# One of eight half items weighed by C in ScalarE's copies between two turns on TensorE, with the softplus work re-placed

**Profiler page.** The page is one execution under the profiler, slowest core; times in us unless marked ns, Lnnn a source line. Parts: engine busy times, 40 slices in busy tenths (PEclk is TensorE's granted clock), DMA queues, the critical chain, the costliest instruction groups (busy, mean ns, idle before and its releaser), DMA issues. The chain is left out here.

```text
span 27775.6 us, 602000 instructions
## 1 busy us (share of the span) xinstructions
PE 26549.1 (96%) x242880; PEld 20092.9 (72%) x242880; DVE 25760.6 (93%) x24446; ACT 19518.1 (70%) x38384; POOL 23393.2 (84%) x10688
## 2 busy tenths in 40 slices
PE   9999999998999999999899999999989999999998
PEld 6776775775777677577577767768857776775785
DVE  8998998997899899899789989989978998998997
ACT  6776775775677677577567767757756776775775
POOL 7996995994799699599479969959948996995994
PEclk9999999999999999999999999999999999999999
DMA  3332332331333233233133323323313332332331
GB/s 109 105 102 84 108 105 85 108 111 54 100 105 104 84 107 106 84 108 111 53 100 106 105 84 105 108 83 108 111 53 102 106 103 84 105 108 85 108 110 54
DMA packets 3556218, 2683.33 MB, mean 97 GB/s; under 512 B 3255588, under 2 KB 3258876, under 8 KB 3294920
## 3 DMA queue, kind: packets, MB, share of 16 engines
q1 hardware_dynamic: 481544, 2622.33, 26.2%
q10 hardware_dynamic: 3071872, 22.20, 6.3%
HBM read 2545.73 MB, written 111.15 MB: 96 GB/s over the span
## 5 line engine op out<-in xcount | busy, mean ns | idle before, releaser
L1069 POOL TENSOR_TENSOR regB<-regB,regA 128x1024 f32<-128x1024 f32 x9216 | 21493.1, 2375 | 524.6 <-ACT carry L929 496.3
L1032 DVE TENSOR_TENSOR_SCAN regB<-regB,carry,ps 128x512 f32<-128x512 f32 x16128 | 19033.4, 1256 | 74.6 <-PE ps L817 67.5
L940 ACT ACTIVATE regB<-regB,a_neg 128x512 f32<-128x512 f32 x18432 | 12176.6, 708 | 1.2 <-issue 0.3
L817 PE MATMUL ps<-regA,regB 64*128 64x128 f32 x147456 | 10744.6, 285 | 105.4 <-DVE regB L1032 59.2
L817 PEld LDWEIGHTS ps<-regA,regB 64*128 64x128 f32 x147456 | 9008.5, 188 | 2399.5 <-issue 2138.5
L831 PE MATMUL ps<-ident,regB 128*128 128x128 f32 x73728 | 10068.8, 280 | 352.2 <-POOL regB L1069 217.9
L831 PEld LDWEIGHTS ps<-ident,regB 128*128 128x128 f32 x73728 | 7938.8, 141 | 2216.0 <-issue 775.2
L929 ACT ACTIVATE carry<-regB 128x2 f32<-128x2 f32 x9216 | 1885.8, 205 | 5514.7 <-DVE regB L1032 4967.3
L1032 DVE TENSOR_TENSOR_SCAN regB<-regB,ps 128x512 f32<-128x512 f32 x2304 | 2602.4, 1198 | 383.4 <-PE ps L817 320.6
L1059 POOL TENSOR_TENSOR regB<-regB,u 128x512 f32<-128x512 f32 x1140 | 1614.8, 1416 | 0.0
L405 POOL TENSOR_TENSOR regB<-regB,u 128x512 f32<-128x512 f32 x12 | 15.2, 1266 | 1591.7 <-DVE regB L453 1591.7
(11 more groups left out here) (117 smaller groups left out, 14527.0 us busy)
## 6 DMA issues: line engine op xcount, KB each, us to landing
regA<-c SPq DMA_DIRECT2D x1536, 1024.0 KB, 4.6
regA<-eye SPq DMA_DIRECT2D x384, 2048.0 KB, 7.7
x_keep<-regA SPq DMA_DIRECT2D x16, 1536.0 KB, 12.5
regA<-x_keep SPq DMA_DIRECT2D x16, 1536.0 KB, 10.9
regB<-xd SPq DMA_DIRECT2D x128, 192.0 KB
pad<-x_in SPq DMA_DIRECT2D x10, 1536.0 KB, 15.9
regA<-x_in SPq DMA_DIRECT2D x8, 1536.0 KB, 10.9
xd<-regB SPq DMA_DIRECT2D x64, 192.0 KB
```

Of the source, the lines that this page charges most:

```text
L817: mm = nc.tensor.matmul(b.rearrange("p (t s) -> p s t", s=2), dtuT[at, up, q, :], diag[at, cp, q, g], start=True, stop=True)
L940: nc.scalar.activation(decays[:, g % 2, s], dt[:, up, :], ACT.Exp, scale=a_neg[:, c[0], d, 2 * g + s:2 * g + s + 1]).then_inc(a_made, 1)
L1032: nc.vector.tensor_tensor_scan(ring[:, g % RING, s, way], decays[:, g % 2, s, way], b[:, s, way], 0.0 if begun else carry[:, d, at:at + 1] ...
L1069: nc.gpsimd.tensor_tensor(ring[:, g % RING], ring[:, g % RING], c_all[:, g], ALU.mult).then_inc(g_made, 1)
```

**Starting point.**

| | before |
|---|---|
| median of 3 runs | 27776.43 us |
| profiled execution | 27777.37 us, span 27775.6 us |
| TensorE (matmul) busy | 26549.1 us, 96% |
| VectorE busy | 25760.6 us, 93% |
| GpSimd busy | 23393.2 us, 84% |
| ScalarE busy | 19518.1 us, 70% |
| 3000 to 3400 us (a scan stage): PE, DVE, ACT, POOL busy | 395.18, 396.61, 316.76, 398.32 us |
| the same stretch, granted TensorE clock | 1.00 |
| L846 (skip product, 128x512), one of its two records, same stretch | 594 ns |
| L964 (ScalarE, y stored strided), L958 (ScalarE, y gathered) | 997 ns, 1088 ns |
| L929 (ScalarE, carry of 2 columns) | 205 ns |
| L1069 (GpSimd, weighing by C, 128x1024) | 2378 ns |

**Computes.**

```python
dts = jnp.einsum('bkrl,kdr->bkdl', dts, dt_w)
A = -jnp.exp(A_logs).reshape(K, D_INNER, D_STATE)
dt = jax.nn.softplus(dts + dt_bias[None, :, :, None])
def step(h, inp):                      # over 4096 tokens, for each of 4 directions
    ut, dt, bt, ct = inp
    h = jnp.exp(dt[..., None] * A) * h + (dt * ut)[..., None] * bt[:, :, None, :]
    y = jnp.einsum('bkdn,bkn->bkd', h, ct)
    return (h, y)
ys = ys + Ds.reshape(1, K, D_INNER, 1) * xs
# the four directions are summed, normalised, gated by silu(z) and projected
```

**Change tried.** Half item 5 is no longer weighed by GpSimd. TensorE turns its two states one after the other into a PSUM bank, ScalarE copies each turned state to SBUF with C as a scale per partition (four copies of 128x128 per state), and TensorE turns these copies back into y with the second turn, which goes from 4 to 12 transposes. C of these two states is loaded once per chunk in a turned layout. VectorE's two softplus operations now lie on both sides of half item 2's second scan; before they lay together behind half item 3. The projection (TensorE), softplus (ScalarE), dt*u (GpSimd) and some of ScalarE's copies move to other half items.

```diff
-PE_LAG, PE_Z, PE_SKIP, PE_Y, PE_TR = 3, 1, 4, 5, 6
-ACT_B, ACT_COL, ACT_IN, ACT_LOG, ACT_YT, ACT_Y, ACT_TR = 4, 1, 2, 3, 3, 6, 7
-DVE_DT = 3
-POOL_DTU = 3
+PE_LAG, PE_Z, PE_SKIP, PE_Y, PE_TR = 3, 0, 4, 5, 6
+ACT_B, ACT_COL, ACT_IN, ACT_LOG, ACT_YT, ACT_Y, ACT_TR = 4, 3, 1, 1, 3, 6, 6
+DVE_DT = 2
+POOL_DTU = 2
+TURNED = 5
+ACT_H0, ACT_H1 = 7, 0
...
+        hT = (regB[:, o:o + T], xd_odd[:, T:2 * T]); o += T
...
+                    def load_cT(c, cp):
+                        k, n, _, _ = c
+                        rows = c_dram[l][k, place(k, n), 2 * TURNED * T:2 * (TURNED + 1) * T]
+                        sp.dma_start(cT[:, cp], rows.rearrange("(s q p) -> p s q", s=2, p=P),
+                                     allow_slow_non_contiguous=True).then_inc(cT_loaded, 16)
...
                     def sums(c, d, g, up):
...
+                        if g == TURNED:
+                            turn_h(c, d, 1, yT_mm)
+                            return
+                        pe.wait_ge(g_made, weighed(c, d, g))
...
+                    def turn_h(c, d, s, turned):
+
+                        pe.wait_ge(scanned, 2 * half(c, d, TURNED) + 2)
+
+                        wait(pe, dtT_made, min(unit(c, d) + 2, (LAST[3] + 1) * NDB))
+
+                        wait(pe, h_kept, 2 * unit(c, d) + s)
+                        for q in range(QS):
+                            at = slice(q * P, (q + 1) * P)
+                            mm = nc.tensor.matmul(ps[:, T_BANK, at], ring[:, TURNED % RING, s, at], ident[:],
+                                                  start=q == 0, stop=q == QS - 1, is_transpose=True)
+                        mm.then_inc(turned, 1)
...
                     def turn_y(c, d, up):
+                        pe.wait_ge(h_kept, 2 * unit(c, d) + 2)
+                        for turned in (*hT, yT):
+                            for q in range(QS):
+                                at = slice(q * P, (q + 1) * P)
+                                mm = nc.tensor.matmul(ps[:, Y_BANK + up, at], turned[:, at], ident[:],
+                                                      start=False, stop=turned is yT and q == QS - 1,
+                                                      is_transpose=True)
...
+                                if nxt and g == PE_TR:
+                                    pe.wait_ge(dtT_made, unit(this, d) + 1)
+                                    turn_dtu(*nxt)
+                                if g == TURNED + 2:
+                                    turn_h(this, d, 0, h_mm)
                                 if (old := behind(this, before, d, g, PE_LAG)):
                                     sums(*old, par_of(old[0], par, this, old[1]))
...
+                    def weigh_turned(c, d, s, cp):
+
+                        U = unit(c, d)
+                        if s == 0:
+                            act.wait_ge(h_mm, U + 1)
+                        else:
+                            act.wait_ge(yT_mm, half(c, d, TURNED) + 1)
...
+                        for q in range(QS):
+                            at = slice(q * P, (q + 1) * P)
+                            kept = nc.scalar.activation(hT[s][:, at], ps[:, T_BANK, at], ACT.Copy,
+                                                        scale=cT[:, cp, s, q:q + 1])
+                        kept.then_inc(h_kept, 1)
...
+                                if g == ACT_H0:
+                                    weigh_turned(this, d, 0, par)
+                                if g == ACT_H1 and (old := behind(this, before, d, 0, PAIRS)):
+                                    weigh_turned(old[0], old[1], 1, (par + (old[0] is not this)) % 2)
...
+                        if g == (TURNED + RING) % PAIRS:
+
+                            wait(dve, carried, J - RING + 1)
...
                         for s in range(2):
+                            if nxt and s == 1 and g == DVE_DT:
+                                bound_log(*nxt)
...
                     def weigh(c, d, g):
 
                         S = c[3]
+                        if g == TURNED:
+                            return
```

More of the change, by code:

```diff
@@ L62 @@
 V_ALL = V_TAP + NDB * TAPS
-B_SCAN = (2 * RING + 4 + 2 + 1 + 2 + 1 + 3 + 1) * T
+B_SCAN = (2 * RING + 4 + 2 + 1 + 2 + 1 + 2 + 1 + 1) * T
 B_STATS = NCB * NCH * 6
@@ L117, in build @@
         dts = regB[:, o:o + T]; o += T
-        sp_t = regB[:, o:o + 3 * T].rearrange("p (s t) -> p s t", s=3); o += 3 * T
+        sp_t = regB[:, o:o + 2 * T].rearrange("p (s t) -> p s t", s=2); o += 2 * T
         yT = regB[:, o:o + T]; o += T
+        hT = (regB[:, o:o + T], xd_odd[:, T:2 * T]); o += T
         decays = regB[:, o:o + 4 * T].rearrange("p (q s t) -> p q s t", q=2, s=2); o += 4 * T
@@ L123, in build @@
         carry = sb("carry", [P, NDB, NS])
-        z_w = xd_odd[0:CB, T:4 * T].rearrange("p (c e) -> p c e", c=NCB)
+        cT = sb("cT", [P, 2, 2, QS])
+        z_w = xd_odd[0:CB, 2 * T:2 * T + NCB * DI].rearrange("p (c e) -> p c e", c=NCB)
         o = 0
@@ L449, in first_dt @@
                         dve.wait_ge(in_mm, NCH)
-                        nc.vector.scalar_tensor_tensor(ps[:, FIRST_Z, :], sp_t[:, 2], LN_SLACK, ps[:, FIRST_Z, :],
+                        nc.vector.scalar_tensor_tensor(ps[:, FIRST_Z, :], sp_t[:, 1], LN_SLACK, ps[:, FIRST_Z, :],
                                                        ALU.add, ALU.min).then_inc(sp_half, 1)
@@ L537, in first_softplus @@
                         act.wait_ge(sp_exp, 1)
-                        nc.scalar.activation(sp_t[:, 2], ps[:, FIRST_Z, :], ACT.Ln, bias=1.0).then_inc(sp_ln, 1)
+                        nc.scalar.activation(sp_t[:, 1], ps[:, FIRST_Z, :], ACT.Ln, bias=1.0).then_inc(sp_ln, 1)
                     nc.scalar.preload_act_table_set("natural_log_exp_and_others")
@@ L681, in scan @@
              z_mm, sp_abs, sp_exp, sp_ln, sp_half, dt_made, dtu_made, tr_mm, dtT_made, diag_loaded,
-             a_made, b_made, scanned, carried, g_made, yT_mm, yT_kept, y_mm, y_kept, dw_loaded, col_made) = sems[:27]
+             a_made, b_made, scanned, carried, g_made, yT_mm, yT_kept, y_mm, y_kept, dw_loaded, col_made,
+             h_mm, h_kept, cT_loaded) = sems[:30]
             c_loaded = (c_q0, c_q1, c_q2, c_q3)
@@ L717, in half, with weighed @@
                 return (c[3] * NDB + d) * PAIRS + g
+            def weighed(c, d, g):
+                return unit(c, d) * (PAIRS - 1) + g + (g < TURNED)
             def par_of(c, par, this, d):
@@ L754, in _ @@
                         load_c(chunk_of(0, 0, 0), h)
+                    load_cT(chunk_of(0, 0, 0), 0)
                     wait_even(sp)
@@ L770, in step @@
                             for h in range(PAIRS // 2):
-                                sp.wait_ge(g_made, half(this, NDB - 1, 2 * h + 1) + 1)
+                                sp.wait_ge(g_made, weighed(this, NDB - 1, 2 * h + (2 * h + 1 != TURNED)))
                                 load_c(after, h)
+                            wait(sp, h_kept, 2 * NDB * S)
+                            load_cT(after, 1 - par)
                         else:
@@ L777, in step @@
                             sp.dma_start(xT[:, 0], x_half_of(l, b, 0)).then_inc(x_half0, 16)
-                            sp.dma_start(z_w, w_in[l]).then_inc(zw_loaded, 16)
+                            sp.dma_start(z_w, w_in[l][:, :, DI:]).then_inc(zw_loaded, 16)
                     chunks(sp, step)
@@ L797, in turn_dtu @@
                         pe.wait_ge(dtu_made, unit(c, d) + 1)
+                        wait(pe, h_kept, 2 * (unit(c, d) - 1))
                         for q in range(QS):
@@ L826, in sums @@
                             wait(pe, y_kept, U - 1)
-                        pe.wait_ge(g_made, J + 1)
+                        if g == TURNED:
+                            turn_h(c, d, 1, yT_mm)
+                            return
+                        pe.wait_ge(g_made, weighed(c, d, g))
                         for s in range(2):
@@ L878, in step @@
                                     turn_y(old[0], old[1], par_of(old[0], par, this, old[1]))
-                                if nxt and g == PE_TR:
-                                    pe.wait_ge(dtT_made, unit(this, d) + 1)
-                                    turn_dtu(*nxt)
                     chunks(pe, step)
@@ L903, in softplus_log @@
                         act.wait_ge(sp_exp, U + 1)
-                        nc.scalar.activation(sp_t[:, 2], ps[:, Z_BANK, :], ACT.Ln,
+                        nc.scalar.activation(sp_t[:, 1], ps[:, Z_BANK, :], ACT.Ln,
                                              bias=1.0).then_inc(sp_ln, 1)
@@ L949, in keep_yT @@
                         nc.scalar.activation(yT, ps[:, Y_BANK + up, :], ACT.Copy).then_inc(yT_kept, 1)
+                    def weigh_turned(c, d, s, cp):
[4 more added lines that the diff above has]
+                            act.wait_ge(yT_mm, half(c, d, TURNED) + 1)
+                        if d == 0:
+                            act.wait_ge(cT_loaded, (c[3] + 1) * 16)
```

(32 more changed lines are left out.)

**Predicted.** A loop through TensorE, ScalarE and VectorE was taken to bound the unit: 22.4 us, 2.4 longer than now, times 1152 units 2750 us, or about 30500 us. Forecast 30300 us, range 28350 to 31100.

**Outcome.** Change in run time: +12.0%.

The changed kernel takes 31094.28 us (median of four runs, 31079.06 to 31137.14) against 27776.39 us before (also four runs, 27764.6 to 27779.45): 3318 us more, ratio 1.1198 with a 95% interval of 1.1185 to 1.1211. Over 1152 units that is 2.88 us per unit.

The account below looks back on a forecast made before the run.

Parts of the forecast that it names:

- the sum: Scan stage: the lengths from half item 4's inputs back to them one unit later, 22.4 us, 2.4 us longer than before; about 30500 us.
- relieving GpSimd frees nothing: Scan stage: GpSimd is as full as VectorE, so taking 2.4 us from it frees nothing while VectorE stays.
- the new work closes a loop through TensorE, ScalarE and VectorE: Scan unit: half item 4's inputs, half item 5's second turn, copies, decays, softplus, half item 2's scans, closing at 22.4 us.
- The loop's length, 22.4 us: Scan unit: second state turned at 14.1 us, ScalarE's work to 19.4, then 3.0 us of scans and softplus on VectorE.
- The chain on TensorE: Half items 4 to 7 take 2.98 + 3.41 + 2.55 + 2.55 us, then 2.6 us until half item 5's second state is turned, at 14.1 us.
- the two carries: ScalarE: two carries stand with the decays and softplus behind the four copies, in the stretch ending at 19.4 us.
- The cut to 30300: Whole kernel: forecast taken as 30300 us instead of about 30500, as some of the order may give way.
- TensorE alone needs 20.6 us per unit: Scan unit: some 19.7 us of TensorE work plus eight transposes, 0.86 us; 0.5 us more than the unit has, making 28350 us.
- The 0.1 us from splitting VectorE's softplus pair: VectorE in the scan unit: splitting the softplus pair may save 0.1 us.

**Why the prediction had the cause, and set the time too low.**

I had forecast 30300 us with a range of 28350 to 31100. The median, 31094 us, lies at its very edge, and the ratio applied to the time before, 31104 us, just outside. The mechanism was right. What failed was the size: the loop's length was summed too short, and then 200 us were taken off the sum. The upper bound of 31100 us had no sum behind it.

- **That relieving GpSimd frees nothing: right.** GpSimd gave up 2.4 us per unit and fell from 84% to 67% busy; in 400 us of a scan stage it now waits 96.2 us. VectorE's scans are not shorter for it (1264 ns mean, 1256 before). With the copies moved out of the loop and the eight transposes left out, GpSimd had the same relief, and the kernel still took 27862.0 us, no less than the 27776.4 before.
- **That the new work closes a loop through TensorE, ScalarE and VectorE, and this is the main cause: right.** The sum went from TensorE's inputs of half item 4 through its turn of half item 5's second state, ScalarE's copies, softplus and decays and VectorE's scans to the same inputs one unit later. ScalarE's four copies of the second turned state came in its program ahead of the decays of half item 1, the softplus and the decays of half item 2, and they could not start before TensorE's turn. With only these copies moved behind the decays of half item 2, with all the work kept, the kernel took 28625.5 us instead of 31094.3: 2469 of 3318 us. With the new schedule but without the two-turn weighing it took 27688.9 us, so the packed softplus alone costs nothing. What the sum did not have is a second path, from ScalarE's delayed carries through GpSimd's weighing to a sum on TensorE, which ended 0.21 us before the loop did.
- **The loop's length, 22.4 us: the step that was mis-sized.** It measured 23.00 us. From the start of TensorE's last first turn to ScalarE's first copy it was 0.70 us where I had 0.43: the sum ended the turn with its last weight load, but its matmuls go on to 0.65 us. The four copies took 1.01 us from the first to the next instruction instead of the 0.85 I had taken from copies of 512 columns. A decay was 0.85 us from its start to the scan that it released where I had 0.7, and the two scans with the softplus operation took 3.10 instead of 3.0. These four are 0.68 us. The chain on TensorE, the decays of half item 1 and the softplus came out within 0.02 us each, and the two carries were 0.1 us shorter together. The missing 0.6 us over 1152 units is 690 us; 30500 + 690 would have been 31190, some 100 us over the measured time. Part of that is rounding: 22.4 less the unit's 20.07 us is 2.33, and the sum took 2.4.
- **The cut to 30300, because "some of the order may give way": wrong.** Nothing gave way. The loop recurs unit by unit: VectorE waited for decays 51 times in 400 us, three times per unit, 1.08 us ahead of half item 1 and 1.10 us ahead of half item 2 in the unit read. The cut was a hedge with no row behind it. Without it the forecast would have been 30500 us, still 594 us too low.
- **That TensorE alone needs 20.6 us per unit: nearly right.** With the copies moved behind the decays of half item 2 the kernel took 28625.5 us, 0.74 us per unit over the time before; that is 20.8 us, with TensorE busy for 395.49 us of 400. Without the eight transposes of the second turn as well it took 27862.0 us.
- **The 0.1 us from splitting VectorE's softplus pair: right as a bound.** The new schedule alone, which splits the pair and moves other work too, was 88 us faster than before, 0.08 us per unit.

On the copies: the Trainium skill (ScalarE: Activation LUTs, section "What ACT_TABLE_LOAD costs") gives an activation 186 ns plus 0.833 ns per column, and about 93 ns more for each operand that is a pointer to a column of scalars. By that page a copy of 128 columns with C as its scale is an estimated 386 ns, and 293 ns without the pointer; the trace has 369 to 379 ns, so it agrees to within 5% with the former. My estimate of 0.85 us was scaled from copies that have no such operand. No run here tells the price of that operand from the price of a small copy.

**What to carry to other kernels.**

When work moves to an engine with idle time, ask what it waits for and what stands behind it in that engine's program; here 1.0 us of copies on an engine 70% busy cost 2469 us, because they could only start late and stood ahead of decays that VectorE needed. Walk from the earliest point at which one unit can start, through every engine in program order, to the same point of the next unit. Take each link up to the start of what it releases, and not to its own last weight load or to the pace of its kind. Compare the loop with the busiest engine's work; here the longer one set the time, 23.0 us against 20.6. The Trainium skill (Perfetto Trace Analysis, section "Optimization Strategy") says to find the gaps on the engine in question and the semaphore that ends them; here those two gaps, 1.08 and 1.10 us ahead of the scans of half items 1 and 2, led straight to the copies that stand ahead of the decays.

**What the runs showed of the hardware that was not expected.**

The small copies were dear for their size. In the changed kernel an activation of 128x512 from PSUM, the first of the softplus, was followed by the next instruction after 0.48 us (3421.19 to 3421.67), while the same 512 columns in four copies of 128, each with its own scale column, took 1.01 us.

A delay on ScalarE reached TensorE by way of GpSimd too: with the exponential and logarithm moved out of the loop, the carry that stood behind the copies held up GpSimd's weighing, this held up a sum on TensorE, and the unit read was 22.0 us where I had estimated 21.2 for the loop without that path.
